# Products of a block of zeros in TensorE's first three rests

## The edit

The products with zeros ahead of the first turn become 10 instead of 8. Three more stand between the first turn and slot 0, and two more in slot 0 between the four gate products with high weights and the two with low ones, ahead of the wait for the low weights. All write bank 7, which the shared part first uses for its down products. Nothing else differs.

```diff
-    WARM = 8
+    WARM, WARM_TURNED, WARM_LOW = 10, 3, 2
...
+            def zeros(times):
+                for _ in range(times):
+                    pe.matmul(banks[7][:, 0:NT * E], B["OH"][:, 0:P], B["OH"][:], start=True, stop=True)
+
             if n == 0:
                 pe.wait_ge(s["nobody"], 1)
-                for _ in range(WARM):
-                    pe.matmul(banks[7][:, 0:NT * E], B["OH"][:, 0:P], B["OH"][:], start=True, stop=True)
+                zeros(WARM)
                 pe.wait_ge(s_const, 16)
...
             if n == 0:
                 first_turn(n)
+                zeros(WARM_TURNED)
...
                         if opening and at == 4:
+                            if not of_up:
+                                zeros(WARM_LOW)
                             pe.wait_ge(*((s_split_up, 2) if of_up else (s_split_lo, 1)))
```

## The computation

```python
x = x + 0.5 * ffn(layernorm(x))     # 4096 rows of 256
x = x + attention(layernorm(x))
x = x + 0.5 * ffn(layernorm(x))

def ffn(x):
    shared_out = (silu(x @ shared_gate.T) * (x @ shared_up.T)) @ shared_down.T   # F = 512
    logits = x @ gate_w.T                                                       # E = 8
    top_id, score = argmax(logits), sigmoid(max(logits))
    # each row, times its score, through the expert top_id: routed_out
    return shared_out + routed_out
```

## The kernel as it stood

| what | before |
|---|---|
| time, median of 3 | 1117.53 us |
| profiled execution, its time | 1114.59 us |
| span of that execution | 1112.8 us |
| TensorE busy | 1070.7 us, 96% of the span |
| VectorE, ScalarE, GpSimd busy | 736.2, 553.9, 533.2 us |
| mean granted TensorE clock | 0.995 of 2.4 GHz |
| rest ahead of the first turn, until 7.84 us | 0.99 us, for VectorE's normalised rows |
| rest ahead of the first gate products, until 10.65 us | 1.49 us, for VectorE's low token part |
| rest ahead of the products with low gate weights, until 12.94 us | 1.06 us, for GpSimd's low weights |
| next rest in the shared part, until 43.98 us | 0.90 us, for VectorE |

### Its profile

The page is one execution under the profiler, slowest core; times in us unless marked ns, Lnnn a source line. Parts: engine busy times, 40 slices in busy tenths (PEclk is TensorE's granted clock), DMA queues, the critical chain, the costliest instruction groups (busy, mean ns, idle before and its releaser), DMA issues.

```text
span 1112.8 us, 29681 instructions
## 1 busy us (share of the span) xinstructions
PE 1070.7 (96%) x11327; PEld 853.0 (77%) x11328; DVE 736.2 (66%) x1384; ACT 553.9 (50%) x920; POOL 533.2 (48%) x746
## 2 busy tenths in 40 slices
PE   8999999999999999999999999899999999999996
PEld 6788887888876677767777777768888887788864
DVE  5736756776664586878878878765347566767752
ACT  4344335666654455456456455343433255666641
POOL 5720554666665562452553541327201726766662
PEclk8999999999999999999999999999999999999999
DMA  7263035232224320000000000105241242322232
GB/s 266 76 261 156 19 122 179 70 125 68 74 67 157 89 76 3 2 4 3 3 4 3 3 3 3 41 2 212 92 170 39 76 157 76 128 74 70 67 110 79
DMA packets 41172, 89.77 MB, mean 81 GB/s; under 512 B 5844, under 2 KB 30551, under 8 KB 40032
## 3 DMA queue, kind: packets, MB, share of 16 engines
q1 hardware_dynamic: 30416, 62.68, 15.9%
q0 software_dynamic: 10368, 25.19, 7.3%
q10 hardware_dynamic: 272, 0.26, 0.1%
HBM read 65.04 MB, written 26.21 MB: 82 GB/s over the span
## 4 chain that ended last, share of the span: by engine, by line
PE 76%; DVE 13%; ACT 4%; issue 3%; DMA 2%; POOL 1%; ACTq 0%; DVEq 0%; POOLq 0%
PE PS L1996 15%; PE PS L1907 12%; PE PS L2010 10%; PE PS L1923 7%; PE PS L2003 3%; PE PS L2135 3%; PE PS L1838 2%; PE PS L2022 2%; PE PS L2255 2%; PE PS L2268 2%; PE PS L1941 2%; DVE A_NM L919 2%; ACT XNT L1412 1%; DVE A_NM L926 1%; PE PS L1934 1%
## 5 line engine op out<-in xcount | busy, mean ns | idle before, releaser
L1996 PE MATMUL PS<-WHL,XGH 128*128 128x512 f32 x528 | 182.3, 426 | 0.7 <-DVE WHL L780 0.6
L1741 POOL TENSOR_TENSOR A_W<-A_XC,CB 128x256 f32<-128x256 f32 x86 | 61.6, 736 | 150.1 <-DVE A_XC L1024 150.1
L2010 PE MATMUL PS<-WD,XNT 128*128 x528 | 126.7, 383 | 0.7 <-DVE HSB L839 0.7
L1308 ACT ACTIVATE XNT<-PS,SCORES 128x512 f32<-128x512 f32 x72 | 49.6, 689 | 140.6 <-PE PS L1996 117.0
L1647 POOL DMA_INDIRECT X<-xs_dram,WHO x72 | 91.3, 1269 | 55.2 <-issue 26.6
L1641 POOL TENSOR_SCALAR XNT<-WD 128x128 f32<-128x128 f32 x64 | 52.0, 831 | 129.3 <-DVE WD L656 129.3
L1996 PEld LDWEIGHTS PS<-WHL,XGH 128*128 128x128 f32 x528 | 94.1, 189 | 17.5 <-issue 1.5
L2010 PEld LDWEIGHTS PS<-WD,XNT 128*128 128x128 f32 x528 | 95.2, 190 | 13.9 <-issue 2.5
L1923 PE MATMUL PS<-SDH,HHL 128*128 128x256 f32 x512 | 103.5, 286 | 2.2 <-DVE X L710 2.0
L1996 PE MATMUL PS<-WHL,XGL 128*128 128x512 f32 x264 | 104.5, 396 | 0.0
L727 DVE TENSOR_TENSOR HHL<-HSB,HHL 128x512 fp32r<-128x512 f32 x64 | 45.7, 714 | 78.5 <-ACT HHL L1269 78.5
(11 more groups left out here) (308 smaller groups left out, 2622.4 us busy)
## 6 DMA issues: line engine op xcount, KB each, us to landing
xs_dram<-WG SPq DMA_DIRECT2D x16, 512.0 KB, 3.0
WU<-in_r_up SPq DMA_DIRECT2D x2, 4096.0 KB
shared_dram<-X SPq DMA_DIRECT2D x16, 512.0 KB, 3.1
WG<-in_r_gate SPq DMA_DIRECT2D x2, 4096.0 KB
WD<-in_r_down SPq DMA_DIRECT2D x4, 2048.0 KB
X<-in_x SPq DMA_DIRECT2D x7, 512.0 KB, 9.4
X<-mid_dram SPq DMA_DIRECT2D x7, 512.0 KB, 3.9
X<-in_r_gate SPq DMA_DIRECT2D x6, 512.0 KB
```

The costliest lines, as they stand in the source:

```text
L1308: act.activation(B["RS"][:, u * F:(u + 1) * F], banks[1 + u % 2][:], ACT.Silu, scale=B["SCORES"][:, bass.ds(t if tile is None else tile, 1 ...
L1741: pool.tensor_tensor(B["W"][:].rearrange("p (a m) -> p a m", m=M)[:, part, :], B["XC"][b % 2][:].rearrange("p (a w) -> p a w", w=XW)[:, pa ...
L1996: ins = pe.matmul(banks[bank][:], tok, w[:, k * F:(k + 1) * F], start=(k == 0 and i == 0), stop=(k == KD - 1 and i == 2))
L2010: ins = pe.matmul(banks[7][:, 0:D], B["HT"][:, u * F + f * P:u * F + (f + 1) * P], B["WD"][:, bass.ds(ex * (KF * D) + f * D, D)], start=(f ...
```

## Expected

GpSimd's rows for group 1 were taken to limit TensorE's 2.8 us lead to 0.6 us off 1117.5 us; with a second clock fall of 1 to 3 us at even odds, it predicted 1117.6 us, range 1115.0 to 1120.0.

## Timing with the edit

The kernel needs nearly the same time, 0.24% less.

The changed kernel took 1112.49 us in the median of 20 runs, and the kernel before, run beside it, 1115.11 us. The ratio is 0.9976, with a 95% interval from 0.9965 to 0.9987: faster by about 2.6 us. (One execution of each, 1517 and 2628 us, was disturbed and is left out of all comparisons.) The median of three that stood in the table before the change, 1117.53 us, lay 2.4 us above the median of the longer series.

A forecast was written before the change was run, and what follows sets the result against it.

The forecast's parts named there:

- that the rest of the program stays as it was: Behind the front: no term given; the sums start from 1117.5 us and change it only by front effects.
- The zeros hold the clock and slot 2 starts at 17.6 us: First feed-forward stage: if zeros hold the clock, products from 12.94 us take 0.233 us each; slot 2 leads by 2.8 us.
- All added zero products end just inside the rests: TensorE's rests of 0.99, 1.49 and 1.06 us: two, three and two zero products at about 0.43 us delay nothing.
- GpSimd's rows of group 1 come by a chain that does not pass TensorE, and the turn behind slot 2 starts at about 22.55 us: Group 1's turn: waits for GpSimd's rows, finished at 22.51 us; starts at about 22.55 instead of 23.16 us.
- The rest that it forecast: TensorE, between slot 2's end at 20.4 us and group 1's turn: 2.1 us of the lead becomes a new rest.
- The new rest may lower the clock again, at even odds: Ahead of dense work behind the new rest: a second clock fall, about even odds, costing 1 to 3 us.
- The later wait: After the possible second clock fall: a later 0.9 us wait may hide some of its cost.
- Of the lead, 0.6 us is kept: Group 1's turn: of slot 2's 2.8 us lead, 0.6 us is kept and 2.1 us becomes a new rest.

## Looking back

### Why the prediction was wrong

**Main cause of the measured outcome.** The kernel became 0.24% faster (ratio 0.9976, 0.9965 to 0.9987) because its 14 more products and weight loads moved the ends of the 256-instruction blocks in which TensorE's program arrives, 500 us further on. With that shift alone, made by cutting 16 filler products at the start of attention into 23 and without any added zeros, the kernel took 1112.07 us beside 1114.56 us for the kernel before, ratio 0.9972. With the zeros kept and the shift undone, by 9 wider filler products, it took 1116.18 us, ratio 1.0016. With the same 9 fillers and seven more zeros, which bring the shift back, it took 1111.59 us, ratio 0.9972. These three show that the place of the code brings the gain. No event in a trace marks a wait for the next block, so that step is read from where and when the rests stand: the product behind a rest that cuts a run is always at place 113 or 114 over a multiple of 256, the rests came six products earlier when the code was moved by 12 instructions, and a transfer of TensorE's program had begun 2.2 to 2.9 us before that product. In the kernel before, three such ends cut runs of small products at 529, 657 and 709 us, for 1.17, 0.98 and 0.75 us; after the change these runs were whole, and the new rests were 0.43, 0.32 and 0.28 us.

**The failed step: that the rest of the program stays as it was.** The sum held only terms of the first 25 us and put everything behind them at nothing. The missing term is the place of the later code. Alone it took 2.5 us off the kernel, and in the two traces the changed kernel goes from +0.49 us at 500 us to -2.85 us at 735 us. The step that the prediction did argue, what the zeros themselves do, is less settled: 1.6 us slower with the code in its old place, but with the shift the kernels with and without zeros took about the same (ratios 0.9976 and 0.9972). The two effects apart add up to about -0.9 us where both together gave -2.6; each of these differences is uncertain by about 1.2 us.

**The level and the size.** The forecast, 1117.6 us, stood on the median of three runs, 1117.53. The series of 20 gave 1115.11 us. Of the 5.1 us between forecast and 1112.49, 2.5 are this and 2.6 the gain. That a change of 0.24% lies within the 0.3% to which the prediction gave a chance of 0.84 is luck: it came from a cause that the prediction did not have.

**The zeros hold the clock and slot 2 starts at 17.6 us: right.** The clock stayed at 1.00 and slot 2 started at 17.77 us.

**All added zero products end just inside the rests: wrong for the first ten in the profiled execution.** The sum took 0.43 us for each. That figure does not follow from the rows it names, where 512 columns took 0.233 us, but at the full clock it is near: seven zero products in a later rest took 3.18 us, 0.45 each. The ten took 7.60 us, 0.76 each, and the first turn started at 8.63 instead of 7.84 us: a record took 0.43 us until 7.3 us here and 0.22 us from then on, where in the kernel before the quicker pace had begun at 5.1 us. In another execution with the same ten the quicker pace began at 6.0 us and the first turn started at 7.99 us. The three and the two that follow took 1.46 and 1.02 us and did fit.

**GpSimd's rows of group 1 come by a chain that does not pass TensorE, and the turn behind slot 2 starts at about 22.55 us: wrong.** The rest that it forecast appeared, but 3.00 us long instead of 2.1, and the turn started at 23.72. The chain does pass TensorE. VectorE works in program order; its split of group 0's tokens waits for the first turn, and the statistics of group 1 stand behind the split, with the first value of the inverse root from which GpSimd starts. The split moved from 9.81 to 10.32 us, that first value from 14.61 to 15.24, GpSimd's rows from 20.32 to 21.08. These rows also took 2.59 us instead of 2.19. They did so in all four traces in which the clock held until slot 2, and not in the two in which it fell (2.17 and 2.19 us). In the four, VectorE's split of a hidden tile (128x512) ran beside them and took 0.97 to 1.01 instead of 0.69 us. That the two engines slow each other there is likely, but no run tests it.

**The new rest may lower the clock again, at even odds: it did.** In the changed kernel the clock was at 0.50 from 24.4 to 27.8 us, and slot 3 started 2.0 us late. With seven more zeros in that rest the clock stayed up and slot 3 was 0.5 us late, so the fall cost 1.5 us there, inside the 1 to 3 us given for it. The later wait hid none of this: it was 0.87 us long again, and behind it the kernel was 1.9 us behind.

**Of the lead, 0.6 us is kept: it was not, with the zeros or without them, once the clock held.** In the four traces in which it held until slot 2 the turn started between 0.14 us earlier and 0.56 us later than before. In one execution of a kernel without any added zeros the clock did not fall in the first 30 us, and the turn still started at 23.27 us, 0.1 us later than at the half clock. Only a shorter fall kept such a lead: in another execution with the same front the clock was low for 3.4 us instead of 6.8, and the turn started at 22.50 us, 0.66 us earlier.

### What to carry to other kernels

A change that adds instructions also moves all later code of that engine; where small products come densely, the ends of its program blocks can cost or give more than the change itself. Before such a gain is credited to the idea, make the same shift without it, and the idea without the shift, with filler cut into more or fewer pieces. And before time is bought for one engine, follow what its next wait hangs on through the in-order engines: here TensorE's lead of 2.6 us ended in a wait for GpSimd, whose rows took 0.4 us longer when TensorE was early.

### What was not expected of the hardware

- Rests at a block's end vary from one execution to the next: with two kernels whose attention code stands alike, the rest near 529 us was 1.17 and 0.55 us, and the one near 709 us 0.75 us and none. The times vary with it: the kernel before ran from 1111.92 to 1116.70 us in 19 runs, the kernel with the shift alone, on the same chip, from 1111.13 to 1112.53 in 7.
- The same front lets the clock fall in one execution and not in another. With nothing changed ahead of 370 us it was at 0.50 for 6.8 us (from 12.0 us), for 3.4 us (from 13.2 us) and not at all.
- The windows show a granted clock of 1.00 for the first microseconds, but the products say otherwise: until 7.3 us in the changed kernel a record of a zero product took 0.43 us, and in the rest near 21 us seven products, 14 records, took 3.18 us, 0.23 each. The early speed is read from the products.
